# A decay table turned by DMA, a tanh kept in SBUF and a clip on VectorE, in a one-core vision-tower kernel

### Which function is being tuned?

```
h = patchify(x) @ W.T + b                       # 32 images x 36 tokens, 768 -> 192
h = h + attn(layernorm(h))                      # attn holds a selective scan and an FFN
h = h + ffn(layernorm(h))                       # 16 experts, top 4

# inside attn:
A = -jnp.exp(A_log)                             # 384 x 16, the same for every token
A_bar = jnp.exp(dt[..., None] * A)
# inside ffn, for every expert:
x_glu, x_lin = jnp.split(t @ w1 + b1, 2, axis=-1)
x_glu = jnp.minimum(x_glu, LIMIT)
x_lin = jnp.clip(x_lin, -LIMIT, LIMIT)
y = (x_glu * sigmoid(ALPHA * x_glu) * (x_lin + 1.0)) @ w2 + b2
```

### What does the change do?

The table `decay_log` is now copied from DRAM to DRAM with its two dimensions exchanged, right behind the loads of the embedding; SyncE waits for that copy, a second DMA lays the table out in SBUF, and ScalarE takes its exponential there as the first thing it does. The transpose on TensorE and its tile go. The tanh of the experts is written to a piece of `scratch` in SBUF that no one used, so the gate product waits for `gate_min` (L1104) and the tanh for `gate_act`. The clip of the linear part moves from GpSimd to VectorE, ahead of L1112 in VectorE's order, and the one-element instruction before it goes.

```diff
-        EMBED_LOADS = (..., (ident[:, :], identity), (raw_decay, decay_log))
+        EMBED_LOADS = (..., (ident[:, :], identity))
...
             for dst, src in EMBED_LOADS:
                 sp.dma_start(dst, src).then_inc(load_embed.sem, 16)
+            sp.dma_start(decay_rows, decay_log.rearrange("p g -> g p"), allow_slow_non_contiguous=True)\
+                .then_inc(decay_turned.sem, 16)
             for dst, src in SSM_LOADS:
                 sp.dma_start(dst, src).then_inc(load_ssm.sem, 16)
             for n in range(3):
                 load_raw(n)
-            sp.wait_ge(decay_exp.sem, 1)
-            for j in range(NJ):
-                sp.dma_start(decay[:, j, :], decay_rows[P // D8 * j:P // D8 * (j + 1), :]
-                             .rearrange("a (b n) -> a b n", n=STATES)).then_inc(load_decay.sem, 16)
             sp.wait_ge(constants.sem, 1)
+            sp.wait_ge(decay_turned.sem, 16)
+            sp.dma_start(decay[:, :, :], decay_rows.rearrange("(j a) (b n) -> (a b) j n", j=NJ, n=STATES))\
+                .then_inc(load_decay.sem, 16)
...
# TensorE
-                    nc.tensor.transpose(pa[0:NJ * GROUPS_PER_BLOCK, 0, 0:P], raw_decay, ident[:, :])\
-                        .then_inc(decay_turned.sem, 1)
...
                 if un:
-                    pe.wait_ge(gate_act.sem, gate_act.at(c, un))
+                    pe.wait_ge(gate_min.sem, gate_min.at(c, un))
                 experts_up(GATE, e, 2 * k * P).then_inc(pe_gate.sem, 1)
...
# ScalarE
-                    act.wait_ge(decay_turned.sem, 1)
-                    activate(decay_rows[:, :], pa[0:NJ * GROUPS_PER_BLOCK, 0, 0:P], ACT.Exp).then_inc(decay_exp.sem, 1)
...
                 act.wait_ge(gate_min.sem, gate_min.at(c, un + 1))
+                if un:
+                    act.wait_ge(gate_act.sem, gate_act.at(c, un))
                 activate(g_tanh, g_min[un % 2], ACT.Tanh, scale=ALPHA / 2).then_inc(g_tanh_ready.sem, 1)
...
+            act.wait_ge(load_decay.sem, 16)
+            activate(decay[:, :, :], decay[:, :, :], ACT.Exp).then_inc(decay_exp.sem, 1)
             act.wait_ge(load_embed.sem, 16 * len(EMBED_LOADS))
...
# the tanh's tile
-        g_tanh = pb[:, GATE, 0:T]
+        l_raw, g_tanh, g_act, glu = (piece(0), piece(1)), piece(2), piece(3), piece(4)
...
# VectorE
+            def experts_linear(c, un):
+                dve.wait_ge(linear_copied.sem, linear_copied.at(c, un + 1))
+                if un >= 2:
+                    dve.wait_ge(glu_ready.sem, glu_ready.at(c, un - 1))
+                dve.tensor_scalar(l_clip[un % 2], l_raw[un % 2], 1.0 + LIMIT, 1.0 - LIMIT, ALU.min, ALU.max)\
+                    .then_inc(linear_clip.sem, 1)
...
# GpSimd
-            def experts_linear(c, un):
-                pool.wait_ge(linear_copied.sem, linear_copied.at(c, un + 1))
-                if un >= 2:
-                    pool.wait_ge(glu_ready.sem, glu_ready.at(c, un - 1))
-                pool.tensor_tensor(pool_waited[:, :], ones[:, 0:1], ones[:, 0:1], ALU.mult)
-                pool.tensor_scalar(l_clip[un % 2], l_raw[un % 2], 1.0 + LIMIT, 1.0 - LIMIT, ALU.min, ALU.max)\
-                    .then_inc(linear_clip.sem, 1)
```

More of the change, by code:

```diff
@@ L185, in vit_tower @@
         decay = sb("decay", [P, NJ, STATES])
-        decay_rows = sb("decay_rows", [NJ * GROUPS_PER_BLOCK, P])
         pick_unit = sb("pick_unit", [P, UNITS, P], F32R)
@@ L193, in vit_tower @@
         after_wait = sb("after_wait", [RT, 1])
-        pool_waited = sb("pool_waited", [RT, 1])
         at, first = {}, 0
@@ L256, in piece @@
             return scratch[:, n * T:(n + 1) * T]
-        l_raw, g_act, glu = (piece(0), piece(1)), piece(3), piece(4)
+        l_raw, g_tanh, g_act, glu = (piece(0), piece(1)), piece(2), piece(3), piece(4)
         g_min, l_clip = (piece(5), piece(6)), (piece(7), piece(8))
@@ L265, in vit_tower @@
         GATE, LINEAR, WEIGHT, SUM, SUM_REST = range(5)
-        g_tanh = pb[:, GATE, 0:T]
+        decay_rows = nc.dram_tensor("decay_rows", [NJ * GROUPS_PER_BLOCK, P], F32).ap()
         w1_store = nc.dram_tensor("w1_store", [PAIRS, P, 3, PAIR_COLS], F32).ap()
@@ L376, in run @@
                     steps["experts_" + step](CHUNKS - 1, i)
-        raw_decay = result[:, 1, 0:NJ * GROUPS_PER_BLOCK]
         raw_state = result[0:64, 0, 0:2 * P].rearrange("p (k n) -> p k n", k=2)
@@ L404, in vit_tower @@
         EMBED_LOADS = ((vec[:, :], vectors), (mean_ones[:, :], ones_mean),
-                       (ident[:, :], identity), (raw_decay, decay_log))
+                       (ident[:, :], identity))
         SSM_LOADS = ((w_in[:, :, :], in_w), (w_in_rest[0:REST, :, :], in_w_rest),
@@ L515, in center @@
                 feature_mean(2, h0, pe_mean)
-                if not after_first(c):
-                    nc.tensor.transpose(pa[0:NJ * GROUPS_PER_BLOCK, 0, 0:P], raw_decay, ident[:, :])\
-                        .then_inc(decay_turned.sem, 1)
             def token_means(bank):
@@ L541, in scale @@
             def scale(c, _):
-                if not after_first(c):
-                    pe.wait_ge(decay_exp.sem, 1)
                 spread_roots(c, 1, (0, 1))
@@ L1151, in _ @@
                 "experts_weights": experts_weights, "experts_gate": experts_gate,
-                "experts_mix": experts_mix,
+                "experts_linear": experts_linear, "experts_mix": experts_mix,
                 "experts_scale": experts_scale, "experts_finish": experts_finish})
@@ L1163, in scale @@
                 if not after_first(c):
-                    pool.wait_ge(load_decay.sem, 16 * NJ)
+                    pool.wait_ge(decay_exp.sem, 1)
                     pool.tensor_scalar(decay[:, :, :], decay[:, :, :], -1.0, None, ALU.mult)\
@@ L1245, in _ @@
                 "variance2": lambda c, _: take_roots(c, 2), "variance3": lambda c, _: take_roots(c, 3),
-                "split_w1": split_w1, "drive_u": drive_u, "read": read_states, "outproj": outproj, "scale3": scale3,
-                "experts_linear": experts_linear, "experts_mix": experts_mix})
+                "split_w1": split_w1, "drive_u": drive_u, "read": read_states, "outproj": outproj, "scale3": scale3, "experts_mix": experts_mix})
 def _twice(w):
```

### What did one profiled run look like?

The page is one execution under the profiler, slowest core; times in us unless marked ns, Lnnn a source line. Parts: engine busy times, 40 slices in busy tenths (PEclk is TensorE's granted clock), DMA queues, the critical chain, the costliest instruction groups (busy, mean ns, idle before and its releaser), DMA issues. The chain is left out here.

```text
span 834.8 us, 10293 instructions
## 1 busy us (share of the span) xinstructions
PE 641.7 (77%) x2853; PEld 467.4 (56%) x2853; DVE 486.4 (58%) x1008; ACT 273.0 (33%) x623; POOL 336.8 (40%) x458
## 2 busy tenths in 40 slices
PE   5766667677787889887677889877787889855886
PEld 4443445456555667566555667566555567544564
DVE  4268872334688864533689764443588874344333
ACT  1375441023733412123733322121734322112121
POOL 2337772122355642322355543221255642324342
PEclk8767797799689999788699999987879999979999
DMA  6933451213101111112111012211111011303230
GB/s 196 330 108 132 152 167 78 114 46 111 56 2 58 57 42 74 68 42 71 49 50 57 0 57 84 93 47 57 57 57 57 0 57 57 114 11 117 110 114 11
DMA packets 15143, 65.88 MB, mean 79 GB/s; under 512 B 2464, under 2 KB 7888, under 8 KB 9808
## 3 DMA queue, kind: packets, MB, share of 16 engines
q1 hardware_dynamic: 15104, 65.47, 22.8%
HBM read 55.12 MB, written 10.32 MB: 78 GB/s over the span
## 5 line engine op out<-in xcount | busy, mean ns | idle before, releaser
L490 PE MATMUL pb<-t_high,w 128*128 128x288 f32 x576 | 158.7, 340 | 49.8 <-DVE scratch L1112 49.6
L1204 POOL TENSOR_TENSOR read<-state,c_all 128x576 f32<-128x576 f32 x92 | 130.0, 1415 | 141.0 <-DVE state L983 133.9
L490 PE MATMUL pa<-bc_parts,pick_state 128*128 128x288 f32 x256 | 108.3, 466 | 81.8 <-DVE state L983 67.9
L983 DVE TENSOR_TENSOR_SCAN state<-a_bar,pa 128x288 f32<-128x288 f32 x192 | 144.3, 752 | 16.9 <-DVE pa L974 1.4
L490 PEld LDWEIGHTS pb<-t_high,w 128*128 128x128 f32 x576 | 106.7, 202 | 73.2 <-DVE scratch L1112 57.3
L753 ACT ACTIVATE a_bar<-dt,decay 128x280 f32<-128x280 f32 x192 | 97.4, 524 | 104.1 <-DVE state L983 104.1
L490 PEld LDWEIGHTS pa<-bc_parts,pick_state 128*128 128x128 f32 x256 | 56.0, 222 | 130.4 <-DVE state L983 107.0
L490 PE MATMUL pa<-read,ident 128*128 128x288 f32 x384 | 124.6, 453 | 4.5 <-DVE read L991 4.4
L753 ACT ACTIVATE scratch<-pb,vec 128x288 f32<-128x288 f32 x96 | 47.9, 499 | 234.3 <-PE pb L490 234.3
L490 PE MATMUL pb<-t_low,w 128*128 128x288 f32 x384 | 113.5, 309 | 0.0
L1216 POOL TENSOR_TENSOR pool_waited<-ones 96x1 f32<-96x1 f32 x96 | 19.0, 197 | 222.9 <-ACT scratch L753 222.8
(11 more groups left out here) (133 smaller groups left out, 760.6 us busy)
## 6 DMA issues: line engine op xcount, KB each, us to landing
w<-w_store SPq DMA_DIRECT2D x32, 1152.0 KB, 5.1
w_store<-w SPq DMA_DIRECT2D x8, 1152.0 KB, 5.0
scratch<-expert_w SPq DMA_DIRECT2D x16, 384.0 KB, 5.7
x_patch<-patches SPq DMA_DIRECT2D x4, 864.0 KB, 4.7
w<-expert_w SPq DMA_DIRECT2D x1, 2304.0 KB, 9.6
x_patch<-patches SPq DMA_DIRECT2D x3, 288.0 KB, 4.1
w_embed<-embed_w SPq DMA_DIRECT2D x3, 256.0 KB, 3.8
hid<-unit_pick SPq DMA_DIRECT2D x1, 576.0 KB, 14.3
```

The lines of the kernel that those rows point to most:

```text
L490: return nc.tensor.matmul(out, lhsT, rhs, start=start, stop=stop)
L983: dve.tensor_tensor_scan(state_half(g), a, b_x, 0.0, ALU.mult, ALU.add).then_inc(scanned.sem, 1)
L1204: pool.tensor_tensor(read[:, i % READ_SLOTS, :], state[:, i % STATE_SLOTS, :], c_pair(i), ALU.mult)\
```

### What were the times without the change?

| | before |
|---|---|
| median of 3 runs | 836.6 us (835.94 to 837.45) |
| profiled execution | 836.6 us, span 834.8 us |
| TensorE matmul busy | 641.7 us (77%) |
| VectorE busy | 486.4 us (58%) |
| ScalarE busy | 273.0 us (33%) |
| GpSimd busy | 336.8 us (40%) |
| 0 to 20 us: TensorE busy, DMA share | 11.79 us, 0.66 |
| 560 to 710 us: TensorE, VectorE busy | 122.70 us, 100.19 us |
| 745 to 835 us: TensorE, VectorE busy | 62.47 us, 33.38 us |

### What did the forecast say?

The prediction saw two bounds: TensorE's gate products waiting for VectorE's L1112 (49.6 us), and the start before ScalarE's first work. Sum: 836.6 + 24 - 19 - 12 = 829.6, rounded to 830 us, between 810 and 856.

### Faster or slower?

Change in run time: +0.84%.

The kernel after takes 845.8 us (median of 17 runs, 837.8 to 850.4) against 837.0 us before (17 runs): 8.9 us slower by the medians, where 830 us was forecast. The ratio of the means is 1.0084 (95% interval 1.0057 to 1.0111), 7.0 us; it leaves out the one execution of after at 850.4 us as a slow one.

The account below looks back on a forecast made before the run.

Parts of the forecast that it names:

- The start: Kernel start: decay table turned in 6144 4-byte pieces at 50 ns each delays ScalarE's first work, +24 us.
- Where the start is counted from: Kernel start: ScalarE starts near 36 us in place of 11.88 us, its first work before the change.
- The loads between the two copies: Kernel start: loads queued between the element copy and the second copy add some 6 us.
- The three small copies of the kernel before: Kernel start before the change: small copies from SBUF took 1.93 us in all and stood in nobody's way.
- All of the start on the path: Kernel start: the whole +24 us counts, since everything follows ScalarE's first embedding activation.
- The last stage: Closing experts stage without scan: gate product no longer waits for L1112, 24 units x 0.8 = 19 us returned.
- The loop: Stages with scan beside experts: of the remaining 29 us of TensorE's wait, 12 us counted as returned.
- The clip hidden in VectorE's wait for the tanh: Experts, VectorE: clip sits before L1112, which waits 62.7 us for the tanh anyway, so it costs nothing.
- The other side: Kernel start: at 110 ns an element the turn takes 42 us, start costs 47 us, kernel 853 us; slower given 0.37.

### Why was the prediction wrong?

The main cause of the slowdown is the first copy of the decay table, which exchanges its dimensions and so moves 24 KB as 6144 pieces of 4 bytes. With the decay path alone changed (copy with exchange, second copy into SBUF, exponential ahead of the embedding) the kernel took 874.3 us against 837.4 us, +36.9 us. The rest of the change, alone, gave 808.3 us, -29.1 us. Together that is +7.8 us, beside the +8.9 us measured for the whole. With the same 24 KB copied without the exchange, in 16 packets of 1.5 KB, and everything else as after, the kernel took 810.9 us; its table then holds the values in another order, so this run prices the copy and is no replacement for it.

- **The start, forecast +24 us: the term that was mis-sized.** The prediction took 50 ns a piece and 384 pieces for each of 16 DMA engines, 19 us for the copy. No run shows 50 ns. The trace of after has 39.4 us from issue to landing, and 35.6 and 36.0 us in two other kernels with the same copy, while the 16 larger packets landed in 4.4 us. The 6128 pieces more, 383 for an engine, cost 31 to 35 us, which is 81 to 91 ns each; landing time over pieces (39.4 us / 384) is 103 ns. The "DMA: Bandwidth & Descriptors" page of the Trainium skill ("Rules for kernel authors") says that a strided last dimension lowers to one descriptor per element; the trace agrees, with 6144 packets under 512 bytes more than the copy without the exchange has (8448 against 2304). The mechanism was right, but the price of a piece, the single number in the sum that no row stood behind, was half of what it had to be, and it decided the sign.
- **Where the start is counted from: an error the other way.** The prediction added copy and loads to ScalarE's first work at 11.88 us. But the copy is issued at 4.97 us, while TensorE still embeds, so some 8 us of it hide there. From 4.97 us, 39.4 us and 8.6 us for the second copy end at 53.0 us, 40 us behind the 13.17 us at which the first embedding activation stood before. Counted so, the prediction's own 19 + 6 us would have cost 17 us and not 24 us, and its forecast would have been farther off.
- **The loads between the two copies, forecast 6 us.** The second copy landed 8.6 us after its issue, at 53 us: 2.6 us more.
- **The three small copies of the kernel before, read as 1.93 us in all.** That is the time in which SyncE issued them; each landed about 1.9 us after its issue. They were in nobody's way, as the prediction said: GpSimd took up the table at 21.07 us without idle time before it.
- **All of the start on the path: right in sum.** With the decay path alone, the first centering (VectorE's first step of the first norm) was 36.3 us late and the end 36.0 us late. The prediction held ScalarE's order to be the door; there was a second one. With the exponential moved behind the embedding the kernel took 834.3 us, only 11.5 us less than 845.8 us. By its trace, the in-projection's weights stood behind the same copy, and on GpSimd the root of the norm stood behind the halving of these weights.
- **The last stage, forecast -19 us: right.** From the last centering to the end it took 95.7 us and not 116.1 us, -20.4 us, and with the tanh in SBUF alone 96.8 us. The gate product starts with no idle time before it.
- **The loop, forecast -12 us: right, though 12 of 29 us was a guess.** With the experts' part alone the stretch from the second chunk to the last norm took 532.4 us in place of 543.7 us, -11.3 us, and with the tanh alone -11.7 us. By the medians the experts' part gave 29.1 us in all where 19 + 12 = 31 us were forecast, and the tanh alone 32.9 us.
- **The clip hidden in VectorE's wait for the tanh: right for the last stage, not in general.** With the clip alone moved to VectorE and the tanh left in PSUM the kernel took 848.8 us, +11.4 us, lost by its trace in the loop of scan and experts; VectorE ran 526.0 us in place of 486.4 us. The wait of 62.7 us is a sum over stages. In the loop the clip stands in VectorE's order with the scan, for whose state TensorE waited 77.1 us in place of 67.9 us; and beside GpSimd's read it takes up to 1.27 us in place of 0.31 us. That the forecast for the experts' part still fits is partly luck: with the tanh in SBUF the move also shortens the gated product from 686 to 453 ns, and 808.3 us with the clip moved against 804.5 us without it do not settle whether it costs anything.
- **The other side** was told with its cause: 110 ns a piece and 853 us. The kernel came out 7 us under that, as part of the copy hides behind the embedding. It was given 0.37; with no row for the price of a piece, nothing made it the less likely case.

Put together with measured terms: 837.0 + 36.9 - 29.1 = 844.8 us, against 845.8 us.

### What carries over to other kernels?

Count the pieces of a DMA and not its bytes: 24 KB in 4-byte pieces took as long to land (35.6 to 39.4 us) as 12 to 13 MB would at the 330 GB/s that the second slice of the page before shows, which is an estimate. A slow transfer at the head of a queue costs through everything behind it, so ask both who waits for its data and who waits for the loads queued after it. And when one term of a sum has no row behind it and is as large as the net gain, the forecast's sign hangs on that term; the chances should be near even, whatever the other terms say.

### What was not expected?

- **The issue itself stalls.** The load issued right behind the element copy held SyncE for 20.42 us (18.45 and 18.29 us in two other kernels with that copy), where an issue of the same load took 0.57 us behind the copy without the exchange. Even loads issued ahead came late: the identity, issued at 4.50 us, landed 12.7 us later in place of 3.5 us, and TensorE waited 4.34 us for the last third of the patches, which had been issued before the copy as well; before, and with the copy without the exchange, it went through all three thirds without such a wait. With the exponential moved behind the embedding the first embedding activation still came at 19.00 us and not at 13.17 us.
- **A tanh in SBUF slows its reader when GpSimd works beside it.** The gated product took 457 ns with the tanh in PSUM and the clip on GpSimd, 686 ns with the tanh in SBUF and the clip on GpSimd, and 453 ns with the tanh in SBUF and the clip on VectorE. In the last stage of the kernel with the tanh alone the two run side by side:

```profile
789.56 0.43 POOL L1219 TENSOR_SCALAR scratch<-scratch 128x288 f32<-128x288 f32 x1
789.59 0.71 DVE L1114 SCALAR_TENSOR_TENSOR scratch<-scratch 128x288 f32<-128x288 f32 x1 [0.79 <-ACT scratch L753]
```

The "SBUF — State Buffer" page of the Trainium skill ("Who interferes with whom") says that a VectorE instruction with two SBUF inputs contends with a GpSimd instruction that reads SBUF, over a shared port pair that is an exclusive lock. The trace agrees, in size too. The product starts 0.03 us after GpSimd's clip and ends 0.31 us behind it (790.30 us behind 789.99 us), and where it met the scan's read instead and took 1.05 to 1.08 us, it again ended 0.30 to 0.32 us behind that. So it waits for the whole of GpSimd's instruction; alone it takes 0.46 us, so 0.15 us of that pass before the wait ends.

Two SBUF inputs are not needed for it. The clip has one, and on VectorE it ended 0.15 to 0.18 us behind GpSimd's instruction wherever the two met, after 0.43 to 1.27 us in place of 0.31 us. With the clip alone on VectorE that was 22 of 96 clips.

- **Open:** the executions of the kernel after fall into two groups, six near 840 us and eleven near 847 us, with mean granted clocks of about 0.871 and 0.856. All but one of the 17 executions of the kernel before lie between 835.9 and 839.2 us (one at 829.2 us), so after is slower in both groups, by about 3 or about 10 us, and the 8.9 us hang on how many fall into each. What tips one into the other was not tried.
